# Expert result rows in planes by expert number, two of three planes loaded before the last blocks end

## The edit

In call 1 alone, VectorE sorts the three places of a token by expert number: plane 0 gets the token's lowest expert, plane 2 its highest. So plane 0 is complete when the blocks of experts 0 to 9 are scattered, plane 1 when those of 0 to 10 are. VectorE works out both counts of scatters for the two scatter semaphores (`planes_counts`), SyncE reads them into registers after its last transpose, waits for them, and loads planes 0 and 1 whole into the space of used-up experts' weights in W1. Plane 2 is loaded, also into W1, after the last scatter. VectorE adds all of plane 1 to plane 0, then each chunk of plane 2; the pooling and the update read the sums in W1. Call 0 keeps its places and loads.

```diff
...
         place = sb("place", [P, NT], I32)
+        planes_full = sb("planes_full", [P, 4], I32)
+        halves = sb("halves", [P, 8], I32)
         mv = sb("mv", [P, T, 2])
...
         assert 3 * chunk <= bufs_at and rest_at[3] + chunk <= AR
-        PL = [[A[:, at:at + chunk] for at in starts]
-              for starts in ([xn_at + c * chunk for c in range(NC)], [bufs_at + c * chunk for c in range(NC)], rest_at)]
+        PL = [[[A[:, at:at + chunk] for at in starts]
+               for starts in ([xn_at + c * chunk for c in range(NC)], [bufs_at + c * chunk for c in range(NC)],
+                              rest_at)],
+              [[W1[:, (k * NC + c) * chunk:(k * NC + c + 1) * chunk] for c in range(NC)] for k in range(K)]]
+        assert (K - 1) * NC * chunk <= (E - 2) * SLOT and K * NC * chunk <= E * SLOT
         OHA = carve(ASSIGN * P, F16, at=xn_at).rearrange("p (g n a) -> p g n a", a=GROUP, n=P)
...
         place_ready = sem("place_ready")
+        full_known = sem("full_known")
         ones_ready = sem("ones_ready")
...
                                        XG[q][:, first * 2 * D:units(b) * 2 * D]).then_inc(turned[q], 16)
+            def load_rows(f, k, c):
+
+                sp.dma_start(PL[f][k][c].rearrange("p (b d) -> p b d", b=B),
+                             y_t[f][k][:, c * B:(c + 1) * B, :]).then_inc(rows_in[k][c], 16)
+
+            def load_plane(f, k):
+
+                for c in range(NC):
+                    load_rows(f, k, c)
+
             def load_between_blocks():
...
                         turn(1, b)
+                    sp.wait_ge(full_known, 1)
+                    _, counts = nc.values_load_multi_w_load_instructions(
+                        planes_full[0:1, 0:4], engines=[mybir.EngineType.SP], min_val=16, max_val=64 * NB * W)
+                    for k in range(K - 1):
+                        for q in range(2):
+                            sp.wait_ge(y_sent[q], counts[2 * k + q])
+                        load_plane(1, k)
+
                 sp.wait_ge(hl_ready, FREE + NB * (f + 1))
...
                     sp.wait_ge(y_sent[q], 16 * SCATTERS[q] * (f + 1))
-                for c in range(NC):
-                    tiles = slice(c * B, (c + 1) * B)
-                    for k in range(K):
-                        sp.dma_start(PL[k][c].rearrange("p (b d) -> p b d", b=B),
-                                     y_t[f][k][:, tiles, :]).then_inc(rows_in[k][c], 16)
+                if f == 0:
+                    for c in range(NC):
+                        for k in range(K):
+                            load_rows(0, k, c)
+                else:
+                    load_plane(1, K - 1)
                 if f == 0:
...
                 for c in range(NC):
-                    pe.wait_ge(sums_added, 2 * (NC * f + c + 1))
+                    pe.wait_ge(sums_added, (2 * (c + 1), 3 * NC + c + 1)[f])
                     for b in range(B):
                         for k in range(KC):
-                            ins = matmul(bank[1 + k][:, 0:B], O[:, c * B + b, k * P:(k + 1) * P], of_batch[:, b, :],
+                            ins = matmul(bank[1 + k][:, 0:B], PL[f][0][c][:, b * D + k * P:b * D + (k + 1) * P], of_batch[:, b, :],
                                          c == 0 and b == 0, c == NC - 1 and b == B - 1)
...
                 step(v.tensor_tensor(BEX, BINC, NBK, ALU.subtract))
+                if f == 1:
+                    step(v.tensor_scalar(halves[:, 0:2], BINC[:, E - 3:E - 1], 1.0, None, ALU.add))
                 step.settle()
...
                 step.settle()
-                step(v.tensor_copy(DI, DF))
+                if f == 0:
+                    step(v.tensor_copy(DI, DF))
+                else:
+
+                    three = DF.rearrange("p (i k) -> p i k", k=K)
+                    ranked = DI.rearrange("p (i k) -> p i k", k=K)
+                    least, most, rest = KN[:, 0:T], KN[:, T:2 * T], KF[:, 0:T]
+                    step(v.tensor_reduce(least, three, AX.X, ALU.min))
+                    step(v.tensor_reduce(most, three, AX.X, ALU.max))
+                    step(v.tensor_reduce(rest, three, AX.X, ALU.add))
+                    step.settle()
+                    step(v.scalar_tensor_tensor(rest, least, -1.0, rest, ALU.mult, ALU.add))
+                    step(v.tensor_copy(ranked[:, :, 0], least))
+                    step(v.tensor_copy(ranked[:, :, 2], most))
+                    step.settle()
+                    step(v.tensor_tensor(ranked[:, :, 1], rest, most, ALU.subtract))
                 step.settle()
...
                 v.tensor_tensor(wexp[:, :], wexp[:, :], cntm, ALU.mult).then_inc(w_ready, 1)
+            def planes_counts():
+
+                v = nc.vector
+                of_queue = planes_full[:, :].rearrange("p (k q) -> p q k", q=2)
+                step(v.tensor_scalar(halves[:, 2:4], halves[:, 0:2], 1, None, ALU.logical_shift_right))
+                step.settle()
+                step(v.tensor_scalar(halves[:, 4:6], halves[:, 2:4], 1, None, ALU.add))
+                step(v.tensor_scalar(halves[:, 6:8], halves[:, 2:4], 1, None, ALU.logical_shift_right))
+                step.settle()
+                step(v.tensor_scalar(halves[:, 4:6], halves[:, 4:6], 1, None, ALU.logical_shift_right))
+                step(v.tensor_scalar(of_queue[:, 1], halves[:, 6:8], 16 * W, 16 * SCATTERS[1], ALU.mult, ALU.add))
+                step.settle()
+                v.tensor_scalar(of_queue[:, 0], halves[:, 4:6], 16 * W, 16 * SCATTERS[0], ALU.mult,
+                                ALU.add).then_inc(full_known, 1)
+                dve.wait_ge(full_known, 1)
+
             def blocks(f):
...
                 block_scales((slice(0, E // 2), slice(0, E))[f])
+                if f == 1:
+                    planes_counts()
                 def split(b, q):
...
                 v = nc.vector
-                for c in range(NC):
-                    dve.wait_ge(rows_in[0][c], 16 * (f + 1))
-                    for k in (1, 2):
-                        dve.wait_ge(rows_in[k][c], 16 * (f + 1))
-                        v.tensor_tensor(PL[0][c], PL[0][c], PL[k][c], ALU.add).then_inc(sums_added, 1)
-                        dve.wait_ge(sums_added, 2 * (NC * f + c) + k)
+                def add_rows(k, c):
+
+                    v.tensor_tensor(PL[f][0][c], PL[f][0][c], PL[f][k][c], ALU.add).then_inc(sums_added, 1)
+
+                if f == 0:
+                    for c in range(NC):
+                        dve.wait_ge(rows_in[0][c], 16)
+                        for k in (1, 2):
+                            dve.wait_ge(rows_in[k][c], 16)
+                            add_rows(k, c)
+                            dve.wait_ge(sums_added, 2 * c + k)
+                else:
+                    for c in range(NC):
+                        dve.wait_ge(rows_in[0][c], 32)
+                        dve.wait_ge(rows_in[1][c], 32)
+                        add_rows(1, c)
+                    for c in range(NC):
+                        dve.wait_ge(rows_in[2][c], 32)
+                        dve.wait_ge(sums_added, 2 * NC + c + 1)
+                        add_rows(2, c)
+                    dve.wait_ge(sums_added, 4 * NC)
                 dve.wait_ge(pool_psum, f + 1)
...
                 step.settle()
-                Ob = O.rearrange("p (c b) d -> p c b d", b=B)
+                sums = (O, W1[:, 0:T * D].rearrange("p (i d) -> p i d", i=T))[f].rearrange("p (c b) d -> p c b d", b=B)
                 def update(chunks, b):
-                    v.scalar_tensor_tensor(Xc[:, chunks, b], Ob[:, chunks, b], gate[:, b:b + 1], Xc[:, chunks, b],
+                    v.scalar_tensor_tensor(Xc[:, chunks, b], sums[:, chunks, b], gate[:, b:b + 1], Xc[:, chunks, b],
                                            ALU.mult, ALU.add).then_inc(x_new, 1)
...
```

## What the kernel has to compute

```python
x = x + 0.5 * ffn(layernorm(x))
x = x + attention(layernorm(x))
x = x + 0.5 * ffn(layernorm(x))

def ffn(x):                                   # x [4, 512, 256]
    probs = softmax(x @ Wr + br)              # 12 experts
    top_vals, top_idx = top_k(probs, 3)
    ew = softmax(top_vals)
    out = 0
    for e in range(12):
        sel = top_idx == e
        w_e = sum(where(sel, ew, 0)) / max(sel.sum(), 1)
        h = relu(x @ w1[e] + b1[e]) @ w2[e] + b2[e]      # 256 -> 640 -> 256
        out += sel.any(-1) * (w_e * h)
    pooled = out.mean(axis=1)
    phi = sigmoid(relu(pooled @ Wp1 + bp1) @ Wp2 + bp2)
    return out * (1 - 0.8 * (phi > 0.7))
```

## Where the time went without the edit

| | |
|---|---|
| time, median of 3 runs | 763.59 us (760.01 to 765.07) |
| the profiled execution: its time, and its span | 763.96 us, 762.1 us |
| mean granted TensorE clock | 0.889 of full speed |
| PE, PEld busy | 624.3 us (82%), 554.3 us (73%) |
| DVE, ACT, POOL busy | 460.7 us, 304.5 us, 321.1 us |
| chain that ended last | PE 62%, DVE 13%, issue 6%, DMA 6%, ACT 5%, SPq 4% |
| L528, row loads, both calls | 24 of 512 KB, median 8.7 us from issue to landing |
| L1555, additions of rows, both calls | 16, mean 1,225 ns; 34.8 us idle before them, 34.7 of it released by the row loads |
| L857, pooling matmuls, both calls | 128, mean 353 ns |

### One profiled run, no edit

How to read it: one execution, slowest core, us unless ns; L and a number is a source line. 1 busy time by engine, 2 the same in 40 slices (tenths; PEclk the granted TensorE clock), 3 DMA queues, 4 the chain that set the end, 5 groups by cost and what they waited for, 6 DMA issues and landing times.

```text
span 762.1 us, 20524 instructions
## 1 busy us (share of the span) xinstructions
PE 624.3 (82%) x7404; PEld 554.3 (73%) x7405; DVE 460.7 (60%) x980; ACT 304.5 (40%) x892; POOL 321.1 (42%) x282
## 2 busy tenths in 40 slices
PE   1423777999999999659999997248999999999964
PEld 1213666999999896558888885148899999999753
DVE  6988896444444542558999988962544444444434
ACT  2959976334443332022323324235344433444200
POOL 1604154677777653011010001324567777776300
PEclk9855899999999999659999997558999999999975
DMA  9994423464444431910000000315444444444193
GB/s 299 375 386 101 142 77 73 129 159 123 118 115 111 117 98 66 314 55 2 2 0 0 0 2 1 111 44 173 109 119 113 115 115 121 120 118 110 49 320 121
DMA packets 109223, 90.02 MB, mean 118 GB/s; under 512 B 68608, under 2 KB 97792, under 8 KB 108800
## 3 DMA queue, kind: packets, MB, share of 16 engines
q1 hardware_dynamic: 97856, 58.58, 27.6%
q0 software_dynamic: 11328, 30.95, 13.2%
HBM read 52.27 MB, written 21.76 MB: 97 GB/s over the span
## 4 chain that ended last, share of the span: by engine, by line
PE 62%; DVE 13%; issue 6%; DMA 6%; ACT 5%; SPq 4%; POOL 1%; ACTq 0%; DVEq 0%; POOLq 0%
PE PS L857 61%; SPq L528 3%; DMA A<-expert_rows 2%; DVE W L1256 2%; ACT A L764 2%; DMA xn_rows<-A 1%; DMA X<-x 1%; DVE A L1309 1%; ACT A L745 1%; DVE A L1477 1%; ACT A L642 1%; ACT A L687 1%; DVE A L1319 1%; DVE A L1475 1%; DMA expert_rows<-A,place 1%
## 5 line engine op out<-in xcount | busy, mean ns | idle before, releaser
L857 PE MATMUL PS<-A,W 128*128 128x128 f16 (+1 forms) x3796 | 250.2, 228 | 26.0 <-DVE W L1256 16.5
L857 PEld LDWEIGHTS PS<-A,W 128*128 (+1 forms) x3796 | 241.4, 107 | 34.1 <-DVE W L1256 18.1
L764 ACT ACTIVATE A<-PS,b1s 128x128 f32<-128x128 f32 x600 | 161.5, 390 | 226.2 <-PE PS L857 226.2
L857 PE MATMUL PS<-W,A 128*128 (+1 forms) x1898 | 238.8, 282 | 3.2 <-DVE A L1477 2.7
L857 PEld LDWEIGHTS PS<-W,A 128*128 128x128 f16 (+1 forms) x1898 | 192.2, 104 | 30.0 <-issue 2.2
L555 POOL DMA_INDIRECT A<-xn_rows,token x118 | 165.6, 1403 | 109.2 <-DVE token L1436 54.1
L1475 DVE CAST A<-A 128x1280 f16<-128x1280 f32 x58 | 48.6, 839 | 205.3 <-ACT A L764 201.6
L572 POOL DMA_INDIRECT expert_rows<-A,place x118 | 119.3, 1011 | 113.9 <-DVE A L1485 95.7
L857 PE MATMUL PS<-A 32*128 32x128 f32 (+3 forms) x1248 | 71.7, 286 | 24.2 <-ACT A L745 21.1
L1477 DVE TENSOR_TENSOR A<-A 128x1280 f16<-128x1280 f32 x58 | 86.6, 1492 | 2.0
L857 PEld LDWEIGHTS PS<-A 32*128 32x128 f32 (+3 forms) x1248 | 57.3, 151 | 36.1 <-DVE A L1403 17.9
(11 more groups left out here) (160 smaller groups left out, 384.5 us busy)
## 6 DMA issues: line engine op xcount, KB each, us to landing
W<-w SPq DMA_DIRECT2D x24, 640.0 KB, 10.4
A<-expert_rows SPq DMA_DIRECT2D x24, 512.0 KB, 8.7
xn_rows<-A SPq DMA_DIRECT2D x8, 512.0 KB, 7.0
A<-b SPq DMA_DIRECT2D x2, 1536.0 KB, 8.2
X<-x SPq DMA_DIRECT2D x4, 512.0 KB, 5.9
out<-X SPq DMA_DIRECT2D x8, 256.0 KB, 3.0
A<-xn_rows,token POOLq DMA_INDIRECT x118, 2.8
expert_rows<-A,place POOLq DMA_INDIRECT x118
```

The costliest lines, as they stand in the source:

```text
L764: return nc.scalar.activation(into[q][:, (c * W + u) * P:(c * W + u + 1) * P], hidden(q, c)[:, u * P:(u + 1) * P], ACT.Relu, bias=b1s[:, b ...
L857: return nc.tensor.matmul(out_, l, r, start=start, stop=stop_, skip_group_check=True)
```

## Forecast, written ahead of the run

Twelve row loads after the last scatter bound the end of call 1; with eight moved ahead, TensorE's four pooling chunks would. Sum: 763.6 - 9.7 at the end + 0.7 for routing = 754.6 us, between 750.0 and 759.5.

## Timing with the edit

The edit saved 1.2% of the run time.

The changed kernel takes 754.89 us, the median of 4 runs (752.05 to 756.85), beside 764.19 us for the kernel before in the same comparison. The ratio is 0.988, 95% interval 0.984 to 0.993: 9 us less, 6 to 12 by the interval.

The account below looks back on a forecast made before the run.

Parts of the forecast that it names:

- loads moved out from behind the last scatter: End of call 1: eight of twelve row loads move ahead, leaving four, landing near 728.0, 729.6, 731.2 and 732.8.
- TensorE's pooling as the next bound: End of call 1: TensorE's four chunks bound the end from 729.3 on, their price set by the clock.
- the gain at the end: End of call 1: pooling ends near 740.3 instead of about 750.0, 9.7 us earlier.
- the price of routing: Routing: one 0.20 us cast becomes three reductions and four small operations, about 0.7 us more on the chain.
- two chunks of pooling fast and two slow: TensorE's pooling in call 1: likeliest the clock falls near 733 again, so pooling ends near 740.3.
- the first load behind the last scatter: End of call 1: of the four loads left behind the scatter, the first lands near 728.0.
- the first step of the counts: Routing of call 1: the counts for the queues were taken as hidden behind the first block's transposes.
- The slower outcome that the prediction feared: Last blocks of call 1: early loads share DMA engines with scatters, blocks lose several us, kernel 767 us; slower: chance 0.06.
- the prediction's 718 for their end: Early loads in call 1: eight at 1.6 us plus 4 us, startable at 702.4, end near 718.

## Afterwards

### Why the prediction was right

The prediction said 754.6 us, between 750.0 and 759.5; measured are 754.89 us. Its mechanism holds: loads moved out from behind the last scatter, TensorE's pooling as the next bound, a small price in routing. Two terms of its sum came out less well, and both the same way: the gain at the end was 8.0 us and not 9.7, the price of routing 0.9 and not 0.7. That the total still agrees to 0.3 us is luck, as the last paragraph of this part shows.

**The main cause.** In call 1 the end of the kernel was bound by twelve row loads issued after the last scatter. The change takes eight of them out from behind it and runs them beside the last blocks. From the start of VectorE's last weighing of a result to the copy of the pooled sums the kernel before takes 31.73 us and the changed one 23.69: 8.0 us less. With the early loading alone undone, and the sorting, the counts and the planes in W1 kept, this stage was back at 32.21 us and the kernel at 764.31 us beside 763.44 for the kernel before, ratio 1.0019 (interval 0.9992 to 1.0047). So the early loads carry the gain, and what comes with them costs a little. With the additions of the early planes held back until the last scatter had landed, the stage took 23.53 us (one execution), so it is the loads that had to be early and not the additions.

**What bounds the end now.** The prediction said that TensorE's four chunks of pooling would take the place of the loads. They do: 64 matmuls run for 11.65 us without a gap. The last load lands 11.6 us earlier than before (733.5 instead of 745.0), about what eight loads of 1.5 us come to, but pooling then goes on for 8.5 us and not for 5.0. That is why the end comes only 8.0 us earlier. With only one plane early (the kernel took 759.83 us), TensorE already ran from the second chunk on without a gap and 4.3 us past the last addition.

**The clock.** The prediction let TensorE's granted clock fall from full (1.00) to half (0.50) near 733, as in the kernel before, with two chunks of pooling fast and two slow, 11.0 us from 729.3 on. The clock fell near 732.7, and pooling took 11.65 us, because it began at 730.34, a microsecond later than reckoned, and so had 2.4 us of the fast time. With the 12 warming matmuls left out that run ahead of pooling (nothing reads their result), the clock was at 0.50 before pooling began, pooling took 13.81 us, and the kernel 756.47 us. So 2.1 us of the 8.0 come from pooling that starts before the clock falls, and 5.9 from the loads themselves.

The Trainium skill's page "TensorE: Matmul & The Clock Gate", section "What's actually happening", bears on this: "the default state is throttled, and activity releases the throttle." The two levels are seen here, 1.00 and 0.50. But the 13.81 us of pooling without the warming matmuls, busy in every window from 728 to 740, ran at 0.50 without being released, and with the change the clock fell in the midst of pooling; here the measurement decides.

**The step that missed: the last scatter.** The prediction let the first load behind the last scatter be issued at 723.96, as before, and land near 728.0; it put at nothing what the additions brought forward do to that scatter. The load was issued at 724.99 and landed at 729.03. VectorE's additions of plane 1, brought forward to 719.12 to 723.76, run beside GpSimd's last scatter, and its instruction took 1.96 us instead of 0.97. With the additions held until that scatter had landed, and the loads as early as with the change, it took 0.97 again; that run is a single execution. Of the 1.7 us by which pooling ended later than predicted (742.0 against 740.3), this is 1.0; the rest, 0.65, is the smaller share of fast pooling, which largely follows from the later start.

The Trainium skill's page "SBUF — State Buffer", section "Who interferes with whom", says that a VectorE instruction with two SBUF inputs contends with a GpSimd instruction that reads SBUF. The scatter's row names `place`, its offsets in SBUF, as an input, and this case agrees in part: the last scatter was held up by 0.99 us, while the one that started at 720.24, also beside the additions, took 0.97 us as before.

**Routing.** Predicted were 0.7 us more for sorting the places; it is 0.9. Three reductions and four small operations, with the waits between them, take 1.05 us where the cast took 0.22, and the first step of the counts adds 0.09, which the prediction had taken as hidden with the others. Those run at 510.1 to 511.2, while the first block's transpose is under way (508.8 to 511.8), as predicted.

**The slower outcome that the prediction feared did not occur.** It named as the strongest way to one that the early loads, beside the scatters of the last blocks, slow those blocks, to a kernel of 767 us. From the gathers' indices to VectorE's last weighing call 1 takes 213.65 us before and 213.52 with the change, so the blocks were not slowed. The loads were issued from 704.47 on, 2 us later than reckoned, and the prediction's 718 for their end is 719.2 by its own terms (702.4, eight times 1.6, and 4); neither mattered, since VectorE's four additions ran from 719.12 on without a wait for a load.

**How good the agreement is.** By the stages of the two traces the change gives 8.0 us at the end and takes 0.9 in routing, 7.1 us; the prediction's own terms, 9.7 and 0.7, make 9.0. The spans of these traces differ by 8.4 us. The other 1.3 lie outside what the prediction counted: 0.7 ahead of call 1's routing, where both kernels do the same, 0.1 in the blocks, and 0.4 behind the pooled sums. This last piece takes 12.0 us in the trace of the kernel before and 11.6 to 11.7 in those of all five kernels that read the sums in W1; what shortens it isn't shown. The medians differ by 9.3 us, and the interval, 6 to 12 us, covers all of these. So 754.6 and 754.89 lie so close by the scatter of the runs: the stages alone would give about 757 (764.2 less 7.1).

### What to carry to other kernels

When a stage waits for the last of many scattered writes, ask which part of the data is complete earlier: sorting by the order in which it is produced can let most of the loading run beside the work before it, and here cost 0.9 us. Once it does, look for the next bound before counting the gain: twelve loads became four, but only 8 of 12 us came back, because TensorE's pooling, 13.8 us at half clock, stood right behind them. And work that is brought forward runs beside something else: here four additions, moved into VectorE's idle time, delayed the very scatter that the rest waits for by 1.0 us.

### What the runs showed of the hardware

- Four additions on VectorE with both inputs in SBUF, one after the other, lengthened an indirect scatter that GpSimd issued beside them from 0.97 to 1.96 us, in both traces that had them so; another scatter beside the same additions kept its 0.97 us. With the additions held back and the same loads in flight it took 0.97 us. Which moment of the scatter is sensitive stays open.
- Pooling matmuls that kept TensorE busy without a gap didn't keep the clock: it fell from 1.00 to 0.50 between 732 and 733 in the midst of them, and stayed at 0.50 for the 9 us that were left. In the kernel before, where pooling began 2.2 us later, it fell in the same microsecond. A chunk of 16 of these matmuls takes 3.45 to 3.58 us at 0.50; by estimate from these rows (11.65 us, of which 9.25 at 0.50, leave 2.4 us at full clock for 1.3 to 1.4 chunks) it is 1.7 to 1.8 us at full clock.
